# Differential linear attention with a gated network on eight cores: head sums of the key-value products moved between engines

## The diff under test

The products of keys and values are laid out with the head outermost, and PE adds them over the heads: 16 matmuls against the identity for a pair of tiles, into a PSUM bank that the large network uses later. DVE takes the query products of all 8 tiles, and reads the key-value sums from that bank; POOL keeps four tiles of key-value products and no query products. PE adds the query products of all tiles. The ring of key-value products grows from 2 to 4 tiles. The projected queries, keys and values are written in another order, by three copies in place of two. The lists of DVE, POOL and PE are put in a new order; that of ACT is not.

```diff
@@ -30,7 +30,7 @@
     NC = DH // PT
     QK = 2 * E
     KV = HD * HD
-    KV_RING = 2
+    KV_RING = 4
     MISC_BANKS = 2
     FFN_BANKS = 3
     W_RING = 4
@@ -104,7 +104,6 @@
         xn = sb("xn", [PT, TILES, E])
         exp_part = sb("exp_part", [PT, 2, PAIR, QK])
         qkv_sb = sb("qkv_sb", [PT, TILES, 3 * E])
-        kv_sb = sb("kv_sb", [PT, TILES, KV])
         kv_prods = sb("kv_prods", [PT, KV_RING, KV * H])
         w_prods = sb("w_prods", [PT, W_RING, H * KV])
         attn_sq = sb("attn_sq", [PT, TILES, E])
@@ -185,8 +184,7 @@
         exp_ready = sem("exp_ready")
         elu_ready = sem("elu_ready")
         kv_prods_ready = each("kv_prods_ready", TILES)
-        kv_summed = sem("kv_summed")
-        kv_ready = sem("kv_ready")
+        kv_ps_ready = sem("kv_ps_ready")
         w_prods_ready = each("w_prods_ready", TILES)
         attn_ready = sem("attn_ready")
         attn_sq_ready = sem("attn_sq_ready")
@@ -280,33 +278,42 @@
             elif place >= FFN_BANKS - len(ffn_banks):
 
                 pe.wait_ge(qkv_ready, PAIRS)
+            elif place >= -len(ffn_banks):
+                for t in tiles(place + len(ffn_banks) + 2) if place + len(ffn_banks) < 2 else ():
+                    pe.wait_ge(w_prods_ready[t], 1)
 
 
         def take_projections(engine, copy):
 
             engine.wait_ge(projections_ps, 1)
             bank = misc_bank("projections", 0)
-            copy(wqkv_centred[:, 0:QK], bank[:, 0:QK], (1.0 + EPS) ** -0.5)
-            copy(wqkv_centred[:, QK:], bank[:, QK:3 * E], (1.0 + EPS) ** -0.5 * SCALE).then_inc(projections_ready, 1)
+            copy(wqkv_centred[:, 0:E].rearrange("p (e h) -> p h e", h=H), bank[:, 0:E].rearrange("p (h e) -> p h e", e=HD),
+                 (1.0 + EPS) ** -0.5)
+            copy(wqkv_centred[:, E:QK].rearrange("p (h e) -> p e h", h=H), bank[:, E:QK].rearrange("p (e h) -> p e h", e=HD),
+                 (1.0 + EPS) ** -0.5)
+            copy(wqkv_centred[:, QK:].rearrange("p (h d) -> p d h", h=H), bank[:, QK:3 * E].rearrange("p (d h) -> p d h", d=HD), (1.0 + EPS) ** -0.5 * SCALE).then_inc(projections_ready, 1)
 
         def take_kv_products(engine, compute, t):
 
             p = t // PAIR
             engine.wait_ge(elu_ready, p + 1)
             if t >= KV_RING:
-                engine.wait_ge(kv_ready, t - KV_RING + 1)
-            k_ap = qkv_sb[:, t, E:QK].rearrange("p (e h) -> p e h", h=H)[:, None, :, :].broadcast_to([PT, HD, HD, H])
-            v_ap = qkv_sb[:, t, QK:].rearrange("p (d h) -> p d h", h=H)[:, :, None, :].broadcast_to([PT, HD, HD, H])
-            compute.tensor_tensor(kv_prods[:, t % KV_RING, :].rearrange("p (d e h) -> p d e h", d=HD, e=HD),
+                engine.wait_ge(kv_ps_ready, (t - KV_RING) // PAIR + 1)
+            k_ap = qkv_sb[:, t, E:QK].rearrange("p (h e) -> p h e", h=H)[:, :, :, None].broadcast_to([PT, H, HD, HD])
+            v_ap = qkv_sb[:, t, QK:].rearrange("p (h d) -> p h d", h=H)[:, :, None, :].broadcast_to([PT, H, HD, HD])
+            compute.tensor_tensor(kv_prods[:, t % KV_RING, :].rearrange("p (h e d) -> p h e d", d=HD, e=HD),
                                   k_ap, v_ap, ALU.mult).then_inc(kv_prods_ready[t], 1)
 
+        def kv_bank(p):
+            return ffn_banks[p % 2][:, 0:PAIR * KV].rearrange("p (t g) -> p t g", g=KV)
+
         def take_w_products(engine, compute, t):
 
-            engine.wait_ge(kv_ready, t + 1)
+            engine.wait_ge(kv_ps_ready, t // PAIR + 1)
             if t >= W_RING:
                 engine.wait_ge(attn_ready, t - W_RING + 1)
-            q_ap = qkv_sb[:, t, 0:E].rearrange("p (h e) -> p e h", e=HD)[:, :, :, None].broadcast_to([PT, HD, H, HD])
-            kv_ap = kv_sb[:, t, :].rearrange("p (d e) -> p e d", d=HD)[:, :, None, :].broadcast_to([PT, HD, H, HD])
+            q_ap = qkv_sb[:, t, 0:E].rearrange("p (e h) -> p e h", e=HD)[:, :, :, None].broadcast_to([PT, HD, H, HD])
+            kv_ap = kv_bank(t // PAIR)[:, t % PAIR, :].rearrange("p (e d) -> p e d", d=HD)[:, :, None, :].broadcast_to([PT, HD, H, HD])
             compute.tensor_tensor(w_prods[:, t % W_RING, :].rearrange("p (e h d) -> p e h d", e=HD, h=H),
                                   q_ap, kv_ap, ALU.mult).then_inc(w_prods_ready[t], 1)
 
@@ -333,18 +340,11 @@
                                   act_hi[name][:, p % 2, j, :].bitcast(f32), ALU.subtract
                                   ).then_inc(lo_ready[name, p % 2][j], 1)
 
-        def must_wait_sums(t, by_dve):
-
-            return t > 0 and ((t - 1) in W_SUMS_ON_DVE) != by_dve
-
         attn_of_pair = attn_ps[:, 0:PTOK].rearrange("p (t e) -> p t e", e=E)
 
         def tile_of(bank, t):
             return bank[:, (t % PAIR) * E:(t % PAIR + 1) * E]
 
-
-        W_SUMS_ON_DVE = (6, 7)
-        W_SUMS_ON_PE = [t for t in range(TILES) if t not in W_SUMS_ON_DVE]
 
         block = ctx.enter_context(nc.Block())
 
@@ -440,9 +440,6 @@
             def kv_products(t):
                 take_kv_products(pool, nc.gpsimd, t)
 
-            def w_products(t):
-                take_w_products(pool, nc.gpsimd, t)
-
             def heads(p):
                 take_heads(pool, nc.gpsimd, p)
 
@@ -453,9 +450,9 @@
                 take_low(pool, nc.gpsimd, name, p, j)
 
             constants(); rstd("in", 0); rstd("in", 1); rstd("in", 2); kv_products(1); gains(); lambda_identity()
-            w_products(0); scale_w3(); scales(); centre_w23(); kv_products(3); rstd("in", 3); w_products(2)
-            kv_products(5); token_gains(0); token_rstd(0); kv_products(6); w_products(5); token_gains(1)
-            token_rstd(1); rstd("attn", 0); w_products(7); rstd("mid", 0); rstd("attn", 1); token_rstd(2)
+            kv_products(3); scale_w3(); scales(); centre_w23(); rstd("in", 3); kv_products(5); token_gains(0)
+            token_rstd(0); kv_products(7); token_gains(1)
+            token_rstd(1); rstd("attn", 0); rstd("mid", 0); rstd("attn", 1); token_rstd(2)
             rstd("mid", 1); token_gains(3); token_rstd(3); low("gate", 0, 0); low("gate", 0, 1); low("gate", 0, 2)
             rstd("attn", 2); low("gate", 1, 0); rstd("mid", 2); low("h1", 0, 1); low("h1", 0, 2); low("gate", 1, 3)
             rstd("attn", 3); low("gate", 2, 0); rstd("mid", 3); low("h1", 1, 1); low("h1", 1, 2); low("gate", 2, 2)
@@ -696,36 +693,12 @@
             def kv_products(t):
                 take_kv_products(dve, nc.vector, t)
 
-            def kv_sums(t):
-                dve.wait_ge(kv_prods_ready[t], 1)
-                sums = nc.vector.tensor_reduce(kv_sb[:, t, :], kv_prods[:, t % KV_RING, :].rearrange("p (g h) -> p g h", h=H),
-                                               X_AXIS, ALU.add)
-                if t not in W_SUMS_ON_DVE:
-                    sums.then_inc(kv_ready, 1)
-                else:
-
-                    sums.then_inc(kv_summed, 1)
-                    dve.wait_ge(kv_summed, W_SUMS_ON_DVE.index(t) + 1)
-                    dve.wait_ge(lambda_ready, 1)
-                    half = kv_sb[:, t, :].rearrange("p (d e) -> p d e", e=HD)[:, :, HALF:]
-                    nc.vector.tensor_scalar(half, half, minus_lambda, None, ALU.mult).then_inc(kv_ready, 1)
-
             def w_products(t):
                 take_w_products(dve, nc.vector, t)
 
             def flag():
                 dve.wait_ge(rest_total_ps, 1)
                 nc.vector.tensor_scalar(has_rests[:, :], misc_bank("rests", 0)[0:1, 0:1], 0.0, None, ALU.is_gt).then_inc(flag_ready, 1)
-
-            def w_sums(t):
-
-                if must_wait_sums(t, True):
-                    dve.wait_ge(attn_ready, t)
-                if t >= PAIR and t % PAIR == 0:
-                    dve.wait_ge(attn_gained, t // PAIR)
-                dve.wait_ge(w_prods_ready[t], 1)
-                nc.vector.tensor_reduce(tile_of(attn_ps, t), w_prods[:, t % W_RING, :].rearrange("p (e g) -> p g e", e=HD),
-                                        X_AXIS, ALU.add).then_inc(attn_ready, 1)
 
             def head_sums(p):
                 dve.wait_ge(attn_sq_ready, p + 1)
@@ -809,12 +782,12 @@
                 last.then_inc(out_ready, 1)
 
             gain_centre(); statistics_in(0); copy_x_t(0); statistics_in(1); copy_x_t(1); statistics_in(2)
-            statistics_in(3); copy_x_t(3); elu(0); lambda_products(); kv_products(0); kv_sums(0); lambda_sum()
-            kv_sums(1); elu(1); weights_high(0); w23_sum_of(); w_products(1); kv_products(2); kv_sums(2); elu(2)
-            kv_sums(3); kv_products(4); head_sums(0); gain_heads(0); w_products(3); heads(0); kv_sums(4); elu(3)
-            kv_sums(5); flag(); tokens(0); head_sums(1); gain_heads(1); w_products(4); kv_sums(6); heads(1); w_products(6)
-            kv_products(7); tokens(1); kv_sums(7); block_residual(0); gain_heads(2); head_sums(2); w_sums(6)
-            w_sums(7); normalise_mid(0); heads(2); head_sums(3); xn2_high(0); block_residual(1); xn2_low(0)
+            statistics_in(3); copy_x_t(3); elu(0); lambda_products(); kv_products(0); lambda_sum(); elu(1)
```

(31 more changed lines are left out.)

## What the kernel has to compute

```python
# x: (16, 512, 128) float32; H = 16 heads, HD = 8, E = 128
def attention(x):
    xn = rms(x, g1)
    Q, K, V = ((xn @ W.T).reshape(b, s, H, HD) for W in (Wq, Wk, Wv))
    Q1, Q2 = split(elu(Q), 2, axis=-1)
    K1, K2 = split(elu(K), 2, axis=-1)
    kv1 = einsum('bshe,bshd->bsed', K1, V) * SCALE     # per token, summed over the 16 heads
    kv2 = einsum('bshe,bshd->bsed', K2, V) * SCALE
    w1 = einsum('bshe,bsed->bshd', Q1, kv1)            # per token, summed over e
    w2 = einsum('bshe,bsed->bshd', Q2, kv2)
    attn = (1 - LAMBDA_INIT) * rms(w1 - lmb * w2, g2)  # per head
    attn = rms(attn.reshape(b, s, E), g3) + attn
    return gelu(attn @ W1.T) @ W2 + attn

x = x + layernorm(attention(layernorm(x)))
x = x + layernorm(ffn(layernorm(x)))                   # gated, two hidden layers of 512
```

## Baseline

| what | value |
|---|---|
| median of 3 runs (lowest, highest) | 130.0 us (129.11, 130.67) |
| profiled execution, its own time | 129.04 us |
| its span on the slowest core | 127.3 us |
| PE busy (706 instructions) | 98.5 us, 77% |
| DVE busy (162) | 88.6 us, 70% |
| POOL busy (90) | 72.0 us, 57% |
| ACT busy (180) | 67.2 us, 53% |

### Profiler output for the unedited kernel

The page is one execution under the profiler, slowest core; times in us unless marked ns, Lnnn a source line. Parts: engine busy times, 40 slices in busy tenths (PEclk is TensorE's granted clock), DMA queues, the critical chain, the costliest instruction groups (busy, mean ns, idle before and its releaser), DMA issues. The chain is left out here.

```text
span 127.3 us, 2014 instructions; the slowest of 8 cores (124.9 to 127.3 us)
## 1 busy us (share of the span) xinstructions
PE 98.5 (77%) x706; PEld 91.2 (72%) x706; DVE 88.6 (70%) x162; ACT 67.2 (53%) x180; POOL 72.0 (57%) x90
## 2 busy tenths in 40 slices
PE   5990999599109915992849889899999999999900
PEld 5960878389009905991739869799999999999900
DVE  0251997999999999977998999659954891200110
ACT  1217039991456304521869869679667553634310
POOL 4052399989994893196938575655743532631120
PEclk9998559999965897799999999999999999999995
DMA  2579951000000000000000000000000100100101
GB/s 52 158 192 283 298 185 52 5 0 0 0 0 3 0 3 0 5 0 3 0 0 0 0 0 5 0 0 0 5 0 0 41 5 5 41 0 0 41 5 46
DMA packets 3452, 4.56 MB, mean 36 GB/s; under 512 B 368, under 2 KB 2160, under 8 KB 3440
## 3 DMA queue, kind: packets, MB, share of 16 engines
q1 hardware_dynamic: 2864, 3.88, 10.0%
q10 hardware_dynamic: 576, 0.52, 1.6%
HBM read 3.88 MB, written 0.52 MB: 35 GB/s over the span
## 5 line engine op out<-in xcount | busy, mean ns | idle before, releaser
L839 PE MATMUL ffn_ps<-ident 128*128 128x128 f32 x138 | 21.8, 315 | 2.2 <-POOL ident L371 1.5
L839 PEld LDWEIGHTS ffn_ps<-ident 128*128 128x128 f32 x138 | 20.7, 230 | 3.4 <-issue 1.6
L300 POOL TENSOR_TENSOR kv_prods<-qkv_sb 128x1024 f32<-128x1024 f32 x4 | 11.4, 2852 | 3.6 <-DVE qkv_sb L693 3.6
L608 ACT ACTIVATE h_act<-ffn_ps,columns_sb 128x256 f32<-128x256 f32 x21 | 9.9, 473 | 6.2 <-PE ffn_ps L963 6.0
L882 PE MATMUL attn_ps<-w_prods,ident 128*128 128x128 f32 x48 | 8.2, 325 | 6.1 <-DVE attn_u L741 5.8
L882 PEld LDWEIGHTS attn_ps<-w_prods,ident 128*128 128x128 f32 x48 | 7.6, 237 | 6.9 <-DVE attn_u L741 6.0
L961 PE MATMUL ffn_ps<-gate_act_hi,h_hi 128*128 128x256 f32 x44 | 11.8, 294 | 0.0
L332 POOL TENSOR_TENSOR gate_act_lo<-gate_act,gate_act_hi 128x256 fp32r<-128x256 f32 x10 | 7.5, 754 | 7.1 <-ACT gate_act_hi L596 3.8
L332 POOL TENSOR_TENSOR h_act_lo<-h_act,h_act_hi 128x256 fp32r<-128x256 f32 x11 | 8.1, 741 | 5.8 <-DVE h_act_hi L797 4.1
L963 PE MATMUL ffn_ps<-gate_act_lo,h_hi 128*128 128x256 f32 x44 | 11.2, 284 | 0.0
L310 POOL TENSOR_TENSOR w_prods<-qkv_sb,kv_sb 128x1024 f32<-128x1024 f32 x4 | 10.6, 2639 | 0.9 <-DVE kv_sb L711 0.9
(11 more groups left out here) (128 smaller groups left out, 309.7 us busy)
## 6 DMA issues: line engine op xcount, KB each, us to landing
h_full<-in_h_t SPq DMA_DIRECT2D x2, 1024.0 KB, 15.2
xs<-in_x ACTq DMA_DIRECT2D x4, 128.0 KB, 5.9
f_full<-in_f_t SPq DMA_DIRECT2D x1, 512.0 KB, 13.0
out<-x SPq DMA_DIRECT2D x4, 128.0 KB, 1.8
w_sb<-in_w SPq DMA_DIRECT2D x1, 320.0 KB, 10.9
wqk_sb<-in_wqk SPq DMA_DIRECT2D x1, 256.0 KB, 4.1
rows_sb<-in_rows SPq DMA_DIRECT2D x1, 134.0 KB, 6.4
columns_sb<-in_columns SPq DMA_DIRECT2D x1, 8.5 KB, 4.0
```

Source lines behind the costliest of these rows:

```text
L300: compute.tensor_tensor(kv_prods[:, t % KV_RING, :].rearrange("p (d e h) -> p d e h", d=HD, e=HD), k_ap, v_ap, ALU.mult).then_inc(kv_prods ...
L608: nc.scalar.activation(act_full[name][:, p % 2, j, :], ffn_bank(name, p, j), ACT.Gelu, scale=scale[:, j:j + 1]).then_inc(full_ready[name], 1)
L839: nc.tensor.matmul(ffn_ps[:, FFN_BANKS - 1, 0:PT], ident[:, :], ident[:, :], start=True, stop=True)
```

## Expected

DVE, busy almost without a gap from 14 to 66 us, was taken to bound the attention. Delays of 2, 2.5 and 1.5 us, with PE's in-order sums added, gave +6 in total: 136 us, range 130 to 141.

## Measured

Slower: a run takes 5.9% more time than it did.

The kernel took 137.25 us (median of 4 runs, 137.03 to 138.94) after the change, and 130.33 us (129.11 to 131.68) before: ratio 1.0591, 95% interval 1.0459 to 1.0722. It is slower. Medians here are over all runs, while ratios and their intervals leave out slowed ones (one die longer at a lower clock, or the whole more than 1.5% above the fastest), so the two can differ a little.

A forecast was written before the change was run, and what follows sets the result against it.

The forecast's parts named there:

- 13.5 us of DVE work taken away: On DVE in the attention: eight head sums at 1.22 us and the last two tiles' sums, 3.78 us, leave its list.
- PE's wait for DVE's products and gains: After the third pair's head sums, PE waits for DVE's two products, tokens and gains: about 4 us.
- the first pair's gains 2 us later: On DVE, delayed 2 us because the second pair's head sums stand before tile 1's sums on PE.
- From the first pair's gains to the start of its transposes: On PE, 11.3 us becomes 13.8: two tiles' sums, third pair's head sums, wait for DVE, tile 4's sums; +2.5.
- From there to the end of the first pair's normalising: Fourth pair's head sums (3.9) and tiles 6 and 7 (3.9) replace DVE's 3.78; token gains save near 2.5; +1.5.
- The mis-sized term: On PE, a tile's 8 matmuls take 1.95 us at this clock; tiles 6 and 7 together 3.9 us.
- the sums of tiles 6 and 7: On PE in place of DVE's 3.78 us, between the first pair's transposes and its normalising: 3.9 us.
- Its strongest other side: DVE's relief and fewer POOL collisions let every pair run earlier, PE's new sums filling its waits: 125 us; faster 0.18.
- POOL's token gains of the second pair: Token gains of 3.60 us, stretched while DVE multiplies, should shrink, saving near 2.5 us.

## Review

### Why the prediction was right

The forecast was slower, 136 us within 130 to 141; measured were 137.25 us, ratio 1.0591 (1.0459 to 1.0722).

The main cause: the change turned independent work into a loop between two lists that are worked off in order. PE's tile sums of a pair wait until DVE's gains (`gain_heads`) of the pair before have read the only bank; PE's new sums over the heads (the head sums) stand behind these tile sums; DVE's query products wait for the head sums; and the gains stand behind the products. The profile after shows both sides, 13.3 us in which DVE waits for the head sums and 8.1 us in which PE waits for the gains. Opening the loop in either place gives the loss back: with two sets of head sums moved ahead of the tile sums in PE's list, and no work changed, the kernel took 130.39 us; with a second bank for the tile sums it took 125.94 us; with both 126.19 us. The same bank in the kernel before changed nothing (ratio 0.9999, 0.9962 to 1.0036), so the loop came with the change. That a matmul can't pass a waiting one agrees with the Trainium skill, page "PSUM — Partial Sum Buffer", section "Engine vs sequencer instructions", which says that matmuls "start and complete in program order": the third pair's products were complete at 32.58 us, PE idled from 35.76 to 38.35, and their head sums started at 43.86.

Point by point, with the medians of the eight cores in the two profiled executions:

- The prediction held that PE's in-order sums, alternating with DVE's products, would make the path longer in spite of 13.5 us of DVE work taken away. That was right, and so was the mechanism: it named the bank that "still holds one pair" and put PE's wait for DVE's products and gains behind the third pair's head sums at about 4 us, where 3.6 were measured (47.70 to 51.33 on the slowest core). DVE's busy time even fell by 21.5 us (88.6 to 67.1), since its products shrank from at best 2.02 to 1.22 us and no longer collide with POOL; it became waiting time.
- It put the first pair's gains 2 us later, for the second pair's head sums stand in front of tile 1's sums. This step was wrong: they came 0.7 us earlier (36.2 against 36.9 us). The delay itself was there: DVE waited 2.79 us for those head sums on the slowest core. What the step left out is that DVE's list up to there, which gave up four head sums for three query products of the same 1.2 us, was no longer held up beside POOL's query products. The activation of the second pair's projections, before and after:

```profile
20.32 2.96 DVE L693 SCALAR_TENSOR_TENSOR qkv_sb<-exp_part,qkv_sb 128x512 f32<-128x512 f32 x1 [0.86 <-ACT exp_part L515]
20.35 0.69 DVE L690 SCALAR_TENSOR_TENSOR qkv_sb<-exp_part,qkv_sb 128x512 f32<-128x512 f32 x1 [1.88 <-ACT exp_part L512]
```

- From the first pair's gains to the start of its transposes (PE's transposes of the pair's result) it had +2.5 us; +3.5 was measured (11.3 to 14.8). From there to the end of the first pair's normalising it had +1.5; +3.2 was measured (16.3 to 19.5). The order of the steps was as forecast. The mis-sized term is the tile sums at 1.95 us each "at this clock", for after most of the idle stretches they ran at a lower one: tile 4's took 1.9 to 3.3 us on the eight cores, with a median of 3.0, and those of the fourth pair, forecast at 3.9, took 5.1 to 5.3 on all of them. The second pair's stayed near 3.8 us on five cores; on the slowest they took 5.36, from 38.35 to 43.71.
- That the sums of tiles 6 and 7 stand in front of the first pair's normalising came true in a way that the forecast doesn't name. They left DVE's list, but ScalarE's list, which was left as it was, has the copy of the second pair's transposes in front of the squares of the first pair: on the slowest core the result was complete at 65.17 us and its squares started at 71.50.
- It did not see the stretch from the first to the second normalised pair, +1.4 us (4.7 to 6.1). There DVE now waits 0.78 and 0.29 us for ScalarE, whose list has a 1.28 us table load in front of what DVE needs; before, ScalarE did this while DVE added tiles 6 and 7. The stretch is 6.1 us with the head sums moved, with the second bank and with both, so neither cure touches it.
- That the total lies 1.3 us from the measured one is in part luck: +2 forecast where -0.7 was measured made up for most of the 4.1 us that the other stretches were short.
- Its strongest other side, 125 us through DVE's relief, named something that is there: with a second bank for the tile sums the changed kernel took 125.94 us, 2.4% less than the kernel before (0.9759, 0.9617 to 0.9902). With the lists and the one bank as they stood it couldn't be had.

POOL's token gains of the second pair shrank as forecast, by 2.9 us where near 2.5 were put: they took 3.60 us before, while DVE multiplied two SBUF inputs, and 0.72 us after, while DVE waited. This agrees with the Trainium skill, page "SBUF — State Buffer", section "SBUF: two separate sides", by which the port pair that DVE and GpSimd share is held by one of them for a whole instruction. Whether the shorter token gains shortened the path, no run shows by itself.

What the runs don't settle is how the 6.9 us divide between the waits and the lower clock. An estimate from the trace after the change: on the median core tile 4's and the fourth pair's sums took 1.1 and 1.5 us more than the 1.9 and 3.7 us that they take at the full clock. Halving the number of head-sum matmuls gave 133.74 us, 3.5 us back where 5.5 were expected, while most cores ran part of the attention at a lower granted clock; and the runs that open the loop take both away, wholly or in part, as the idle time goes with the wait.

### What to carry to other kernels

Before work moves from a busy engine to an idle one, follow the path through both lists in order: work whose inputs are ready is not free if it stands behind an instruction that waits, and two lists that wait for each other turn a saving into idle time. Put such work in front of the wait, or give the waiting instruction a buffer of its own; here a place in the list was worth 6.9 us and a PSUM bank 11.3 us, and the same bank nothing as long as the other engine set the pace. A wait's price in the profile (5.8 us for the bank in the kernel before) is no forecast of what its removal brings: look for what ends next.

### What the runs showed of the hardware

DVE's products of 128x1024 with one input in PSUM and rows read contiguously took 1.22 us each, as long as DVE's key-value products from two SBUF inputs read contiguously, where the same query products with both inputs in SBUF and the key-value sums read in steps of eight had taken 2.02 us at best. The granted clock of TensorE was 1.00 between 44.0 and 51.3 us after the change on the slowest core, and 0.58 in the 3.2 us that followed the idle stretch of 2.74 us at the end of that window. In the windows view the columns are the stretch, its length, busy us of PE, PEld, DVE, ACT and POOL with their instructions, granted clock and DMA:

```profile
44.00:51.30 7.30, 4.59 (x40) 4.40 (x40) 4.81 (x8) 0.45 (x2) 0.04 (x1) 1.00 0.00 0
51.30:54.50 3.20, 3.17 (x17) 3.17 (x18) 0.43 (x1) 0.23 (x1) 0.72 (x1) 0.58 0.01 3
```

A value near 0.5 is the lower of the clock's two levels, 1.2 GHz. Here an idle stretch of about 2.7 us on PE cost more than itself: the tile sums of 1.9 us behind it took 3.2. Not each such stretch did: on core 2 of the same execution the same tile's sums took 1.9 us, at a granted clock of 1.00, behind an idle stretch of the same 2.74 us. With half of the head sums left out, the clock fell on six of the eight cores in the second pair's head sums, where it had been 1.00 on seven after the change, and part of the gain was lost to that.
